# A two-layer graph network: the end of one batch moved against the start of the next

### What is the reference?

```python
# first layer, per batch
scores = clip(einsum(q, k) / sqrt(32), -10, 10)        # 4 heads, keys in 8 chunks of 128
scores = where(mask == 0, -10, scores)
attn   = softmax(scores over the 128 keys of a chunk)  # each chunk has its own softmax
ctx    = einsum(attn, v)                               # summed over the chunks
y      = layernorm(ctx @ Wo.T + bo + x) * gamma + beta
h      = layernorm(x + y)
# second layer, per batch
Wh     = h @ W
e      = leaky_relu(Wh @ a[:128] + (Wh @ a[128:]).T, 0.2)
alpha  = softmax(where(adj > 0, e, -inf), over all 1024 nodes)
out    = layernorm(h + elu(alpha @ Wh))
```

### What was edited?

- Four score tiles of the next batch, not two, are made ahead of the last two products: tiles 0 and 1 ahead of `times_wh(6)`, 2 and 3 ahead of `times_wh(7)`. From the second batch on, tile 0 goes to `ps[0]`, tile 1 to `ps_rest`, tile 2 to `ps[1]` and tile 3 to `ps[0]`; the order of the later ones in the two `ps` buffers is exchanged.
- The last two joins come after the clips of tiles 3 and 4 and no longer after 0 and 3; ScalarE's ELU pieces for them after exponentials 1 and 3.
- The output's statistics of all batches but the last are taken by VectorE after clips 12 and 16. GpSimd works out mean and variance in small operations ahead of the third accumulating DMA, ScalarE the reciprocal deviation after exponential 22, and GpSimd the shift ahead of the fourth.
- VectorE's two variances and eight normalising tiles per batch are gone; ScalarE normalises the eight tiles a stage later, in `layers` of the next batch, three of them between the two copies of the transposed input and five behind. The stores are issued a batch later too.
- The last batch's tail is as before.

```diff
-    EARLY = 2
+    EARLY = 4
...
+        def ps_scores(i, g):
+
+            return (ps[0], ps_rest)[g] if i and g < 2 else ps[(g + int(i > 0)) % 2]
...
-        TAIL_ACT = {0: ("elu", 6), 1: ("rstd", 0), 2: ("elu", 7), 11: ("rstd", 1)}
-        TAIL_DVE = {0: ("join", 6), 1: ("out", 0), 3: ("join", 7), 7: ("stats", 1), 8: ("variance", 1),
-                    12: ("out", 1)}
+        TAIL_ACT = {1: ("elu", 6), 3: ("elu", 7), 22: ("out_rstd", 0)}
+        TAIL_DVE = {3: ("join", 6), 4: ("join", 7), 12: ("stats", 0), 16: ("stats", 1)}
+        OUT_VARIANCE, OUT_SHIFT = 3, 4
...
-                store(i, 0)
+                if i:
+                    store(i - 1, 0)
+                    store(i - 1, 1)
                 if i < B - 2:
                     load_x(i + 2)
-                store(i, 1)
+            store(B - 1, 0)
+            store(B - 1, 1)
...
+            def out_variance(i):
+
+                first, second = out_stats[:, :, 1], out_stats[:, :, 4]
+                pool.wait_ge(joined_stats, i * 2 + 2)
+                pool.tensor_tensor(out_halves[:, 0, :], first, second, ALU.add)
+                pool.tensor_tensor(out_halves[:, 2, :], out_stats[:, :, 2], out_stats[:, :, 5], ALU.add)
+                chain(pool.tensor_tensor(out_halves[:, 1, :], first, second, ALU.subtract))
+                pool.tensor_scalar(out_mean[:], out_halves[:, 0, :], 0.5, None, ALU.mult)
+                chain(pool.tensor_tensor(out_halves[:, 3, :], out_halves[:, 1, :], out_halves[:, 1, :],
+                                         ALU.mult))
+                chain(pool.tensor_scalar(out_halves[:, 1, :], out_halves[:, 3, :], F / 4, None, ALU.mult))
+                pool.tensor_tensor(out_var[:], out_halves[:, 1, :], out_halves[:, 2, :], ALU.add
+                                   ).then_inc(out_var_ready, 1)
+
+            def out_shifts(i):
+                pool.wait_ge(out_rstd_ready, i + 1)
+                chain(pool.tensor_tensor(out_halves[:, 0, :], out_mean[:], out_rstd[:], ALU.mult))
+                pool.tensor_scalar(out_shift[:], out_halves[:, 0, :], -1.0, None, ALU.mult
+                                   ).then_inc(out_shift_ready, 1)
...
+            def out_tiles(i, which):
+
+                act.wait_ge(out_shift_ready, i + 1)
+                act.wait_ge(out_stored, i * 32 + 16)
+                for t in which:
+                    b = slice(t * P, (t + 1) * P)
+                    ins = act.activation(out_sb[:, b], h1[:, b], ACT.Identity, bias=out_shift[:, t:t + 1],
+                                         scale=out_rstd[:, t:t + 1])
+                    if t % (NT // 2) == NT // 2 - 1:
+                        ins.then_inc(out_ready, 1)
...
                 if not last:
-                    save_xT(i + 1)
-                rstd_of(i * 4 + 1)
+                    save_xT(i + 1, 0)
+                if i:
+                    out_tiles(i - 1, range(0, 3))
+                if not last:
+                    save_xT(i + 1, 1)
+                if i:
+                    out_tiles(i - 1, range(3, NT))
+                rstd_of(i * 2 + 1)
...
                 elif g == 1:
+                    pe.wait_ge(max_ready, i * NT)
+                elif g == 2:
                     pe.wait_ge(pT_act, i * NT)
                     pe.wait_ge(pT_dve, i * NT)
+                elif g == 3:
+                    pe.wait_ge(exp_ready, i * NT * HEADS + 1)
                 else:
                     pe.wait_ge(exp_ready, i * NT * HEADS + g - 1)
...
                     if t == NT - 1 and not last:
                         scores(i + 1, 0, 0)
+                        scores(i + 1, 0, 1)
                     times_wh(t - 1)
                 if not last:
-                    scores(i + 1, 0, 1)
+                    scores(i + 1, 0, 2)
+                    scores(i + 1, 0, 3)
                 times_wh(NT - 1)
...
-                end("stats", 0)
-                end("variance", 0)
+                if last:
+                    end("stats", 0)
+                    end("variance", 0)
                 return end
```

More of the change, by code:

```diff
@@ L117, in build @@
         neg_max = sb("neg_max", [P, NT])
+        out_stats = sb("out_stats", [P, NT, 6])
+        out_halves = sb("out_halves", [P, 4, NT])
+        out_mean = sb("out_mean", [P, NT])
+        out_var = sb("out_var", [P, NT])
+        out_ln = sb("out_ln", [P, NT])
+        out_rstd = sb("out_rstd", [P, NT])
+        out_shift = sb("out_shift", [P, NT])
         den = sb("den", [P, NT])
@@ L241, in build @@
         h_read = sem("h_read")
+        joined_stats = sem("joined_stats")
+        pool_chain = sem("pool_chain")
+        out_var_ready = sem("out_var_ready")
+        out_rstd_ready = sem("out_rstd_ready")
+        out_shift_ready = sem("out_shift_ready")
         out_ready = sem("out_ready")
@@ L336, in residuals, with chain @@
                                    ).then_inc(xb_ready, 16)
+            steps = [0]
+            def chain(ins):
+                steps[0] += 1
+                ins.then_inc(pool_chain, 1)
+                pool.wait_ge(pool_chain, steps[0])
+            def out_variance(i):
[15 more added lines that the diff above has]
+                                   ).then_inc(out_shift_ready, 1)
             def batch(i):
@@ L341, in batch @@
                 for j in range(1, SUMMED + 1):
+                    if i and j == OUT_VARIANCE:
+                        out_variance(i - 1)
+                    elif i and j == OUT_SHIFT:
+                        out_shifts(i - 1)
                     pool.wait_ge(u_scaled, i * (NT + 1) + j + 1)
@@ L372, in rstd_of, with save_xT @@
                 act.activation(dst[:, w], ln_var[:, w], ACT.Exp, scale=-0.5).then_inc(rstd_ready, 1)
[L375 to L379, removed]
+            def save_xT(i, half):
+                s = slice(half * HALF, (half + 1) * HALF)
+                act.wait_ge(xT_ps, i * 2 + half + 1)
+                act.activation(xT[:, s], ps[0][:, s], ACT.Copy).then_inc(xT_ready, 1)
+            def out_tiles(i, which):
[7 more added lines that the diff above has]
+                        ins.then_inc(out_ready, 1)
             def high_part(i, n):
@@ L404, in exponential @@
                     act.wait_ge(h_ps, i * NT - int(g == E_SLOTS))
-                act.activation(slot(g), ps[g % 2][:], ACT.Exp, scale=SCALE
+                act.activation(slot(g), ps_scores(i, g)[:], ACT.Exp, scale=SCALE
                                ).then_inc(exp_ready, 1)
@@ L419, in inverse @@
                                    ).then_inc(r_ready, 1)
-                for g in range(0 if i else EARLY, NT * HEADS):
+                for g in range(0 if i else 2, NT * HEADS):
                     exponential(i, g, tail)
@@ L440, in layers @@
                 if not last:
-                    save_xT(i + 1)
-                rstd_of(i * 4 + 1)
+                    save_xT(i + 1, 0)
[6 more added lines that the diff above has]
+                rstd_of(i * 2 + 1)
                 act.wait_ge(shift_ready, i + 1)
-                act.wait_ge(rstd_ready, i * 4 + 1)
+                act.wait_ge(rstd_ready, i * 2 + 1)
                 for t in range(NT // 2, NT):
@@ L458, in layers @@
                     save_v(i + 1, ps_rest)
-                rstd_of(i * 4 + 2, dst=rstd_x[:, :, 0])
+                rstd_of(i * 2 + 2, dst=rstd_x[:, :, 0])
                 if not last:
@@ L497, in second_end @@
                                    ).then_inc(elu_ready, 1)
+                elif step == "out_rstd":
+                    act.wait_ge(out_var_ready, i + 1)
+                    act.activation(out_ln[:], out_var[:], ACT.Ln, bias=eps_col[:], scale=1.0 / F
+                                   ).then_inc(act_chain, 1)
+                    steps[0] += 1
+                    act.wait_ge(act_chain, steps[0])
+                    act.activation(out_rstd[:], out_ln[:], ACT.Exp, scale=-0.5).then_inc(out_rstd_ready, 1)
                 elif step == "rstd":
-                    rstd_of(i * 4 + 3 + n, slice(n * NT // 2, (n + 1) * NT // 2))
-            save_xT(0)
+                    rstd_of(i * 2 + 3 + n, slice(n * NT // 2, (n + 1) * NT // 2))
+            save_xT(0, 0)
+            save_xT(0, 1)
             act.wait_ge(wT_ps, 2)
@@ L533, in _ @@
             layers(B - 1, True)
-            for step in TAIL_ACT.values():
+            for step in (("elu", 6), ("rstd", 0), ("elu", 7), ("rstd", 1)):
                 second_end(B - 1, *step)
@@ L586, in scores @@
                     s = slice(half * HALF, (half + 1) * HALF)
-                    mm = pe.matmul(ps[g % 2][:, s], k_st[:, h, j * P:(j + 1) * P], q_st[:, h, s],
+                    mm = pe.matmul(ps_scores(i, g)[:, s], k_st[:, h, j * P:(j + 1) * P], q_st[:, h, s],
                                    start=True, stop=True)
@@ L644, in sums @@
                     mm.then_inc(sums_ready, 1)
-                for g in range(EARLY, NT * HEADS + HEADS + LAG, 2):
+                for g in range(EARLY if i else 2, NT * HEADS + HEADS + LAG, 2):
```

(18 more changed lines are left out.)

### What does the profiler show before the change?

One profiled execution on the slowest core, in us unless ns is written; L12 is line 12 of the kernel. 1 busy time (PEld: TensorE's weight loads), 2 busy tenths in 40 slices (PEclk: granted clock), 3 DMA queues, 4 the chain that ended last, 5 costly groups with the idle time before them and its releaser, 6 DMA issues.

```text
span 807.7 us, 13840 instructions
## 1 busy us (share of the span) xinstructions
PE 726.1 (90%) x5077; PEld 421.3 (52%) x5085; DVE 722.5 (89%) x1499; ACT 648.9 (80%) x892; POOL 64.1 (8%) x84
## 2 busy tenths in 40 slices
PE   6599989998989999899989998999998998989795
PEld 4222675336843378335863368533783347733485
DVE  2788898999899988998989989999889999899786
ACT  5588697986988788897888969888688978889474
POOL 0101000010101001010010100001010100101000
PEclk9699999999999999999999999999999999999788
DMA  7514375244644286152851537434572428515100
GB/s 258 133 27 88 70 180 122 59 85 103 163 89 88 56 176 139 53 99 59 183 144 40 101 82 177 98 65 80 131 164 60 92 54 186 131 30 99 27 1 26
DMA packets 40978, 81.11 MB, mean 100 GB/s; under 512 B 6096, under 2 KB 23504, under 8 KB 40912
## 3 DMA queue, kind: packets, MB, share of 16 engines
q0 software_dynamic: 10368, 37.75, 22.8%
q1 hardware_dynamic: 29680, 42.29, 21.9%
q10 hardware_dynamic: 864, 0.20, 0.1%
HBM read 8.92 MB, written 4.19 MB: 16 GB/s over the span
## 4 chain that ended last, share of the span: by engine, by line
PE 39%; DVE 29%; ACT 18%; issue 9%; DMA 4%; SPq 0%; DVEq 0%; ACTq 0%; POOLq 0%
DVE p_sb L830 7%; DVE e_sb L830 6%; PE ps_rest L642 6%; PE ps_u L733 5%; PE ps_u L627 5%; ACT p_sb L472 5%; PE ps L721 4%; PE ps L587 4%; ACT p_sb L466 4%; DMA acc<-u_sb 3%; DVE u_sb L815 3%; PE ps L600 2%; ACT p_sb L405 2%; DVE p_sb L946 2%; DVE u_sb L892 2%
## 5 line engine op out<-in xcount | busy, mean ns | idle before, releaser
L405 ACT ACTIVATE p_sb<-ps 128x1024 f32<-128x1024 f32 x184 | 178.8, 1027 | 15.8 <-PE ps L587 8.2
L830 DVE SCALAR_TENSOR_TENSOR p_sb<-p_sb,clip_t 128x1024 f32<-128x1024 f32 x161 | 188.3, 1215 | 0.0
L587 PE MATMUL ps<-q_st,k_st 128*128 128x512 f32 x448 | 141.5, 427 | 12.3 <-ACT p_sb L405 7.7
L627 PE MATMUL ps_u<-p_sb,v_sb 128*32 128x512 f32 x736 | 119.8, 597 | 11.6 <-DVE acc L815 7.0
L587 PEld LDWEIGHTS ps<-q_st,k_st 128*128 128x128 f32 x448 | 73.5, 189 | 105.3 <-ACT p_sb L405 66.8
L733 PE MATMUL ps_u<-u_sb,p_sb 128*128 128x128 f32 x1024 | 124.9, 275 | 0.0
L642 PE MATMUL ps_rest<-p_sb,ones 128*32 128x512 f32 x736 | 121.8, 602 | 0.0
L733 PEld LDWEIGHTS ps_u<-u_sb,p_sb 128*128 128x128 f32 x1024 | 120.3, 192 | 1.3
L466 ACT ACTIVATE p_sb<-p_sb,sd_col 128x1024 f32<-128x1024 f32 x64 | 73.2, 1144 | 23.8 <-DVE row_max L946 23.8
L721 PE MATMUL ps<-ident,p_sb 128*128 128x128 f32 x512 | 69.9, 279 | 21.0 <-ACT p_sb L472 20.5
L414 ACT ACTIVATE u_sb<-ps_rest 128x1024 f32<-128x1024 f32 (+1 forms) x72 | 66.6, 925 | 25.0 <-PE ps_rest L642 25.0
(11 more groups left out here) (119 smaller groups left out, 912.1 us busy)
## 6 DMA issues: line engine op xcount, KB each, us to landing
acc<-u_sb POOLq DMA_DIRECT2D x40, 512.0 KB, 4.5
q_st<-u_sb SPq DMA_DIRECT2D x112, 128.0 KB, 2.4
k_st<-u_sb SPq DMA_DIRECT2D x112, 128.0 KB, 2.4
xb_sb<-rows POOLq DMA_DIRECT2D x16, 512.0 KB, 4.5
xb_sb<-x_sb POOLq DMA_DIRECT2D x16, 512.0 KB, 6.3
x_sb<-in_x SPq DMA_DIRECT2D x8, 512.0 KB, 4.2
out_dram<-u_sb SPq DMA_DIRECT2D x16, 256.0 KB, 2.3
u_sb<-in_adj SPq DMA_DIRECT2D x4, 512.0 KB, 8.3
```

The source lines that it names most:

```text
L405: act.activation(slot(g), ps[g % 2][:], ACT.Exp, scale=SCALE).then_inc(exp_ready, 1)
L587: mm = pe.matmul(ps[g % 2][:, s], k_st[:, h, j * P:(j + 1) * P], q_st[:, h, s], start=True, stop=True)
L627: mm = pe.matmul(ps_u[d, s], v_sb[:, j, d], probs(j, h, half), start=True, stop=True)
L830: dve.scalar_tensor_tensor(out=slot(g), in0=slot(g), scalar=LO, in1=clip_t[:, j, :], op0=ALU.max, op1=ALU.min).then_inc(probs_ready, 1)
```

### How fast was the old version?

| what | value |
|---|---|
| median of 3 runs | 808.55 us (807.97 to 808.84) |
| the profiled execution | 809.66 us, its span 807.7 us |
| TensorE, matmuls | 726.1 us busy (90%) |
| VectorE | 722.5 us busy (89%) |
| ScalarE | 648.9 us busy (80%) |
| GpSimd | 64.1 us busy (8%) |
| chain of waits | TensorE 39%, VectorE 29%, ScalarE 18%, issue 9%, DMA 4% |

### Did it help?

Change in run time: +1.2%.

The changed kernel is slower by 1.2%: 819.37 us median of four runs (815.77 to 820.23) against 808.69 us for the kernel before, now also of four runs, a ratio of 1.0115 with a 95% interval of 1.0095 to 1.0136. Medians and ratios here are of fast runs; one run, in the last experiment, counts as slow and is left out. The profiled execution has a span of 818.4 us.

A forecast was written before the change was run, and what follows sets the result against it. VectorE was taken to set the pace around the change, TensorE later. Freeing VectorE was worth at most 25 us; TensorE could catch up 2.6 us per batch, about 18 us in seven, less a little: 792 us, range 786 to 801.

The forecast's parts named there:

- GpSimd's small operations are off the path: GpSimd's added operations for the output's variance and shift were taken to lie off the chain of waits and cost nothing.
- VectorE set the pace: From the last join of a batch's second layer until about 250 us, the chain runs almost wholly over VectorE; later TensorE leads.
- The clips begin 1.5 us sooner: Between batches, statistics move behind the clips, so clip 0 can start about 1.5 us sooner, fed by two more score tiles.
- TensorE's catching up: TensorE regains time idled behind VectorE in 226 to 232 and 238 to 244 us: 1.5 and 1.15, 2.6 us per batch.
- the forecast of 18 us in all: TensorE's catching up of 2.6 us per batch, over seven batches, about 18 us, before a little was taken off.
- ScalarE's eight normalising tiles are free: Eight tiles, 0.36 us each, 2.9 us, counted free where ScalarE waits for the projection and its variance, TensorE carrying the chain.
- The way to the slow side that I named: The tiles' 2.9 us delay the next stage's reciprocal deviation, clips gain only 0.9 us: about 822 us; chance of slower 0.06.
- its 3.5 us: VectorE's work to be removed per batch: two normalisations of 1.02 us and two variances of about 0.74 us each.

The follow-up runs named there:

- the last experiment: The changed kernel with ScalarE's reciprocal deviation moved behind exponential 27 and GpSimd's shift behind its fifth accumulating DMA: 825.55 us, ratio 1.0204.

### Why was the prediction wrong?

The forecast was 792 us (786 to 801); the measured time is 819.37 us, against 808.69 us before.

**The main cause.** The change gives the output's variance to GpSimd at a place, ahead of its third accumulating DMA, where VectorE clips tile after tile. While four clips run back to back, GpSimd's first addition, a matter of 0.20 us, takes 3.75 us in all seven batches, and a later one 1.38 us beside one more clip. ScalarE's reciprocal deviation waits for the result in the midst of the exponentials, 23.3 us in seven waits; TensorE stands 21.0 us behind these, and in five of seven batches then runs part of the stage at half its clock. With the same GpSimd operations made behind its last DMA, and the reciprocal deviation at the head of the next stage, the kernel takes 784.75 us; with the variance on VectorE instead, 789.83 us. The change as it was made lost 34.6 us (819.37 against 784.75) that it could have kept. Most of it can be placed: from the first head sums to the projection a batch takes 44.6 to 44.9 us with GpSimd's operations behind the last DMA; as changed it takes 47.9 us in the two batches that kept the full clock, so some 3 us for the wait, and 49.5 to 50.5 us in the five that did not, so 1.6 us or more for the clock.

**The step that failed: "GpSimd's small operations are off the path."** The prediction put them at nothing, and no row had priced them: GpSimd did nothing but issue DMAs in that stage, so the profile of before showed no operation of its own against the clips. Nor did I follow who waits for them. ScalarE's step stands behind exponential 22 in its program, and while it waited, for 3.35 us, exponential 23 stood too; GpSimd's next step is a DMA of the serial chain, which went out 1.8 us behind its operand (259.27 against 257.50 us). Moving ScalarE's step alone showed the second: 825.55 us, with that wait gone from ScalarE; in five of seven batches the DMA then went out some 5 us late, and the two DMAs behind it and the end of the stage with it.

**What held: VectorE set the pace, and freeing it pays.** The clips begin 1.5 us sooner, as forecast (2.67 us after the last transposes start, 4.18 before). TensorE's catching up was put at 2.6 us per batch; up to the fifth set of head sums it got 1.2 us at the start and, in the third batch, 2.05 us behind it, 3.25 us. With GpSimd's operations behind the last DMA this reaches the end: 784.75 us against 808.28 us for the kernel before in the same series is 3.4 us per overlapped batch, so that the forecast of 18 us in all was too small rather than too large.

**What held: ScalarE's eight normalising tiles are free.** They take 3.3 us (three in 1.25, five in 2.02; 2.9 was forecast), and from the projection to the first row maximum a batch takes 12.3 us at the shortest, before and after (12.9 and 13.0 us on average over the six batches that another follows). The way to the slow side that I named, these tiles ahead of the next reciprocal deviation, wasn't the one; its time of 822 us came close by chance.

**What was missing: the early tiles alone are worth nothing.** Early tiles and later joins, with the norm left on VectorE and its waits moved out of the way, give 808.79 us, no change: the clips start sooner, but VectorE still has its 3.5 us to do before the stage ends and is busy for 47.0 of the 47.8 us from the first head sums to the projection. The norm moved off VectorE without the early tiles wasn't run. With the norm badly placed (ScalarE's two steps a few exponentials too early) the same kernel takes 821.95 us, by the same kind of wait (1.33 and 2.40 us of ScalarE in the third batch).

### What carries over to other kernels?

Before a small step goes to an idle engine, ask three things of its new place: what runs beside it there and from where that reads, what the consumer's queue holds behind the wait, and what its own queue holds behind the step. A value that is needed a stage later is best asked for a stage later: with ScalarE's step at the head of the next stage, the way from the projection to the first row maximum took 12.9 us on average, as before the change. When one consumer's wait is taken away, look for the next in line before counting the gain: here ScalarE's wait also emptied VectorE of the clips that held GpSimd, and without it the hold grew longer.

### What did the runs show of the hardware?

In these traces a GpSimd operation that reads SBUF was held up beside VectorE operations with both inputs in SBUF: it took 0.20 us alone or beside a scaling with one PSUM input, 1.38 us against one clip, 2.12 us against the rest of two, 3.75 us against the rest of four and 4.79 us against four. Mostly it wasn't let in between two clips that follow each other, but not always: in two batches of the kernel with ScalarE's step alone moved later, an addition waited 1.04 and 1.03 us for one clip and got in with two more clips right behind it. What decides this was not tried. A memset got through in the middle of the clips (0.43 us), and so did DMA issues (0.86 us; 0.84 us on average before). The Trainium skill, page "SBUF — State Buffer", section "Who interferes with whom", says that a VectorE instruction with two SBUF inputs contends with a GpSimd instruction that reads SBUF, and not with one that only writes it. The traces here agree on both: 1.38 us for the reading operation against a clip, 0.43 us for the memset. VectorE didn't pay in return: a clip of `p_sb` took 1215 ns before and 1221 ns after.

TensorE, idle for 3.0 us in a stretch of otherwise full work, came back at a granted clock of 1.00 and fell to 0.50 about a microsecond later (1.00 in 260 to 261 us, 0.50 in 262 to 263 us); the same idle time had no such consequence in two of the seven batches. What tells the two apart was not tried.
